# A gated graph network: taken sums in their own buffer, the new state's transposes and store after r, the closing network half a group later

### Which function is being tuned?

```python
def step(h, Wl):                       # h: 6250 x 256, five times
    m = h @ Wl
    agg = segment_sum(m[src], dst)
    gi, gh = agg @ w_ih.T + b_ih, h @ w_hh.T + b_hh
    r = sigmoid(ir + hr); z = sigmoid(iz + hz)
    ng = tanh(in_ + r * hn)
    return (1.0 - z) * ng + z * h
y = relu(relu(concat[h, x] @ l0_w.T + l0_b) @ l1_w.T + l1_b)   # then layernorm(x + y)
```

### Which lines change?

`agg_row` and `agg_t` move into `wt`, the buffer for the round's combined weight, which is idle during the gates. In `round_of`, the gates of a place come ahead of the transposes of the one behind, which move from n = 0 to n = 1, after r's product; with them ScalarE's row and state copies and the store. r's product waits for the transposed sums only after its first two old-state matmuls. Two waits are new, on the step of `u` and on the addition of the place before, since the waits for the new state no longer imply them; both semaphores start at 1. In the last round, hid moves from n = 0 to n = 1 and `y` between n's and z's products (`between`); xt's and x3's transposes go to n = 0 of the next half-turn, the deviation, proj and their DMA to n = 3, the load of `xs` to n = 0 ahead of `take`.

```diff
-        agg_row, agg_t = dd[0:LANES].rearrange("p s n -> p (s n)"), ng
+        agg_row, agg_t = wt[0:LANES, 0, :], wt[:, 1, :].rearrange("p (s n) -> p s n", s=2)
...
                     for n, (weight, of) in enumerate(pairs):
+                        if n == 2 and s == 0 and turned is not None:
+                            pe.wait_ge(agg_t_ok, turned)
...
                 if n == 0:
+                    pe.wait_ge(u_step, place + 1)
                     product(h_b, 2, [(w_hh, old), (w_hh, old)])
                     pe.wait_ge(taken, place + 1)
+                    pe.wait_ge(u_ok, place + 1)
...
                 if n == 1:
-                    pe.wait_ge(agg_t_ok, place + 1)
-                    product(r_b, 0, [(w_hh, old), (w_hh, old), (w_comb, sums), (w_comb, sums)]).then_inc(rh_ps, 1)
+                    product(r_b, 0, [(w_hh, old), (w_hh, old), (w_comb, sums), (w_comb, sums)], place + 1)\
+                        .then_inc(rh_ps, 1)
                 if n == 2:
                     product(n_b, 2, [(w_comb, sums), (w_comb, sums)])
+                    between()
...
-                            if n == 0 and turn.has(b, 1):
+                            if now is not None:
+                                gates(turn, n, b, now)
+                            if n == 1 and turn.has(b, 1):
                                 pe.wait_ge(new_ok, turn.place(b, 1) + 1)
...
-                            if n == 0 and back is not None:
-                                act.wait_ge(rows_ps_ok, turn.place(b, 1) + 1)
                             if n == 0 and now is not None:
                                 take(turn, b, now)
-                            if n == 0 and back is not None:
-
+                            if now is not None:
+                                gate(turn, n, b, now)
+                            if n == 1 and back is not None:
+                                act.wait_ge(rows_ps_ok, turn.place(b, 1) + 1)
                                 act.wait_ge(stored[1 - odd], (turn.pair - 2) * 16 + 16)
...
-                        if n == 1 and turn.has(b, 1):
+                        if n == 2 and turn.has(b, 1):
                             step = Steps(dve, y_step, turn.place_in_round(b, 1) * 2)
...
+            dve.sem_inc(u_step, 1)
+            dve.sem_inc(u_ok, 1)
```

More of the change, by code:

```diff
@@ L1784, in _, with product @@
         def _(pe):
-            def product(b, gate, pairs, first=True, end=True):
+            def product(b, gate, pairs, turned=None):
                 for s in range(2):
@@ L1839, in _, with gates @@
             sums = [agg_t[:, k, 0:LANES] for k in range(2)]
-            def gates(turn, n, b, col, rnd):
+            def gates(turn, n, b, col, between=lambda: None):
                 place = turn.place(b)
@@ L1883, in _, with output @@
             combine(LAST)
+            def output(turn, b):
+                pe.wait_ge(hid_ok, turn.place_in_round(b, 1) + 1)
+                if turn.has(b, 2):
+                    pe.wait_ge(x3t_ok, turn.place_in_round(b, 2) + 1)
+                for k in range(2):
+                    last = pe.matmul(y_ps[0:LANES, :], hid[:, k, 0:LANES], K["l1_t"][:, k, :],
+                                     start=(k == 0), stop=(k == 1))
+                last.then_inc(y_ps_ok, 1)
             def last_body(turn):
@@ L1891, in last_body @@
                             near_half(turn, b, n, LAST)
+                        if n == 2 and now is None and back is not None:
+                            output(turn, b)
+                        if now is not None:
+                            gates(turn, n, b, now, between=lambda: output(turn, b) if back is not None else None)
                         if n == 0 and back is not None:
+                            if turn.first == 2:
+                                pe.wait_ge(loaded, 16 * 5)
+                            if turn.has(b, 2):
+                                pe.wait_ge(y_step, turn.place_in_round(b, 2) * 2 + 1)
+                            pe.wait_ge(xs_in[1 - odd], (turn.i - 2) * 16 + 16)
+                            pe.transpose(xt_ps[:, 0:LANES], xs[:, 1 - odd, :], K["ident"][0:LANES, 0:LANES])\
+                                .then_inc(xt_ps_ok, 1)
+                        if n == 0 and turn.has(b, 2):
+                            if back is None:
+                                pe.wait_ge(y_step, turn.place_in_round(b, 2) * 2 + 1)
+                            pe.wait_ge(x3_ok, turn.place_in_round(b, 2) + 1)
+                            pe.transpose(x3t_ps[:, 0:LANES], x3[:, odd, :], K["ident"][0:LANES, 0:LANES])\
+                                .then_inc(x3t_ps_ok, 1)
+                        if n == 1 and back is not None:
                             pe.wait_ge(xt_ok, turn.place_in_round(b, 1) + 1)
@@ L1902, in last_body @@
                             last.then_inc(hid_ps_ok, 1)
[L1903 to L1909, removed]
+                        if n == 3 and turn.has(b, 2):
                             pe.wait_ge(x3t_ok, turn.place_in_round(b, 2) + 1)
@@ L1916, in last_body @@
                                 .then_inc(proj_ps_ok, 1)
[L1917 to L1934, removed]
                     for part in turn.parts(b):
@@ L2181, in last_body @@
                             norm.moments(dve, y[:], turn.place_in_round(b, 1))
-                        if n == 2 and turn.has(b, 1):
+                        if now is not None:
+                            gate(turn, n, b, now)
+                        if n == 3 and turn.has(b, 1):
                             if turn.has(b, 3):
```

61 lines of the change are left out of this document (29 added, 32 removed).

### What does the profiler show before the change?

How to read it: one execution, slowest core, us unless ns; L and a number is a source line. 1 busy time by engine, 2 the same in 40 slices (tenths; PEclk the granted TensorE clock), 3 DMA queues, 4 the chain that set the end, 5 groups by cost and what they waited for, 6 DMA issues and landing times. The chain is left out here.

```text
span 9217.0 us, 161192 instructions
## 1 busy us (share of the span) xinstructions
PE 6321.3 (69%) x36545; PEld 5422.1 (59%) x36546; DVE 5538.1 (60%) x13908; ACT 2573.6 (28%) x6583; POOL 6496.5 (70%) x7005
## 2 busy tenths in 40 slices
PE   0000255543444598878887888888887888879998
PEld 0000233332333487767777777767776777768887
DVE  9999444433444466646664566546664666546666
ACT  4223111112333121111112111211111333346665
POOL 1777777776777777757775777757775766657776
PEclk9955566665555699989998999989998999989999
DMA  4000222212222344424442444344443444212223
GB/s 150 7 7 18 63 80 78 77 56 69 59 60 59 99 143 137 138 83 144 137 140 79 147 137 138 110 119 139 138 136 88 133 121 122 76 47 65 64 63 54
DMA packets 428099, 870.70 MB, mean 94 GB/s; under 512 B 117433, under 2 KB 229680, under 8 KB 427349
## 3 DMA queue, kind: packets, MB, share of 16 engines
q0 software_dynamic: 269952, 615.62, 24.8%
q10 hardware_dynamic: 122250, 189.76, 6.1%
q1 hardware_dynamic: 35529, 61.49, 2.1%
HBM read 763.02 MB, written 103.40 MB: 94 GB/s over the span
## 5 line engine op out<-in xcount | busy, mean ns | idle before, releaser
L1027 POOL DMA_INDIRECT rows<-state_table,rec x3440 | 3270.1, 951 | 1344.9 <-issue 1213.5
L1100 PE MATMUL l_prod<-rows,onehot 128*125 x10728 | 2619.3, 397 | 1285.4 <-SPq L1041 504.3
L1141 DVE TENSOR_TENSOR agg<-agg,l_prod 125x256 f32 (+2 forms) x5364 | 2036.1, 380 | 2135.3 <-PE l_prod L1100 1043.8
L1100 PEld LDWEIGHTS l_prod<-rows,onehot 128*125 128x125 f32 x10728 | 1999.2, 222 | 1713.0 <-issue 1525.0
L2306 POOL DMA_INDIRECT w_area<-xcol_table,l_slots x832 | 785.3, 944 | 355.5 <-issue 250.2
L1027 POOL DMA_INDIRECT rows<-rel_table,rec x782 | 738.7, 945 | 258.0 <-issue 237.7
L1027 POOL DMA_INDIRECT rows<-in_x_dram,rec x782 | 738.7, 945 | 253.9 <-issue 231.6
L1835 PE MATMUL l_prod<-l_sources,rec 125*125 125x256 f32 x3000 | 693.6, 382 | 21.2 <-DMA rec<-dense_table 20.4
L474 POOL DMA_INDIRECT slots_table<-rec_stage,row_stage x528 | 552.1, 1046 | 161.8 <-issue 143.4
L1835 PEld LDWEIGHTS l_prod<-l_sources,rec 125*125 125x125 f32 x3000 | 562.3, 189 | 116.6 <-DMA rec<-dense_table 25.8
L1790 PE MATMUL l_rh<-state,w_area 128*128 x4000 | 614.1, 289 | 19.0 <-ACT l_ng L1960 19.0
(11 more groups left out here) (428 smaller groups left out, 10158.4 us busy)
## 6 DMA issues: line engine op xcount, KB each, us to landing
rec<-dense_table ACTq DMA_DIRECT2D x125, 732.4 KB
rows<-state_table,rec POOLq DMA_INDIRECT x3440
l_sources<-state_table ACTq DMA_DIRECT2D x125, 250.0 KB
rel_table<-l_relrow ACTq DMA_DIRECT2D x50, 500.0 KB
state_table<-l_row ACTq DMA_DIRECT2D x200, 125.0 KB
dense_table<-late_rec SPq DMA_DIRECT2D x50, 366.2 KB
w_area<-xcol_table,l_slots POOLq DMA_INDIRECT x832
rows<-in_x_dram,rec POOLq DMA_INDIRECT x782
```

The costliest lines, as they stand in the source:

```text
L1027: pool.indirect_dma_start(out=K["rows"][:, r, 0:width], out_offset=None, in_=table, in_offset=bass.IndirectOffsetOnAxis(ap=K["rec"][:, wor ...
L1100: last = pe.matmul(slots[k][0:LANES, 0:width], K["onehot"][:, h % ONEHOTS, k, :], rows[:, bass.ds(at[k], width)], start=True, stop=True)
L1141: dve.tensor_tensor(into, into, of, ALU.add).then_inc(S.added, 1)
```

### What were the times without the change?

| | |
|---|---|
| median of 3 runs | 9221.34 us |
| the profiled execution | 9218.77 us, span 9217.0 us |
| mean granted TensorE clock | 0.842 |
| PE, DVE, ScalarE, POOL busy | 6321.3, 5538.1, 2573.6, 6496.5 us |
| from the first round's products (L1943) to the fourth layer | 3134.7 to about 8138 us |

### Did it help?

| | before | after |
|---|---|---|
| median of 4 runs each | 9221.28 us (9219.21 to 9234.48) | 9069.45 us (9056.25 to 9073.26) |
| profiled execution, span | 9218.77, 9217.0 | 9073.26, 9071.5 |
| rounds 1 to 4 | 3883.2 | 3766.5 |
| last near stretch | 986.3 | 962.6 |
| last tail | 134.2 | 128.1 |

A forecast was written before the change was run, and what follows sets the result against it. POOL's gathers were taken to bound the first four near stretches, and chained places the tails. Savings of 119 + 68 + 12 = 199 us gave 9019.8, with 2.6 for the median 9022 us; range 8960 to 9118.

The forecast's parts named there:

- step a: Tails of rounds 1 to 4: own buffer and later transposes make a place 8.2 us instead of 12.8, saving 119 us.
- The rival of half clock: Tails: the shorter gap doesn't keep PE at 2.4 GHz, a place takes about 12 us; 9113 us, chance 0.11.
- b, c: Gated rounds: new waits on PE cost 0 us; row store behind r costs 0, at most 12 us in the tails.
- The rival with z queued behind the store: First four rounds: ScalarE's z sigmoid waits for the row store, making the kernel slower, 9358 us at 2 us beyond; chance 0.04.
- d: Last near stretch: closing network half a group later, half-turns 19.7 us on average instead of 21.47, saving 68 us.
- the gathers' rival: Last near stretch reaches the pace of POOL's gathers, bound 104 us saved there; 8986 us in all, chance 0.11.
- The rival that ScalarE's queue eats all 68: Last round: pair load, xs and colrow ahead of take on ScalarE cancel the 68 us; 9090 us, chance 0.14.
- The last tail: Last round's tail: a place takes 15.1 us instead of 16.8, saving 12 us over seven places; bounds -10 and 30.
- The table load: Last round on ScalarE: a load priced at 1.28 us without drain; the skill's 2.66 us would lose 8 of the 12.

The follow-up runs named there:

- experiment 5: The changed kernel, but r waits for the transposed sums ahead of all its 16 products instead of the last 12; 9105.0 us.
- experiment 1: The changed kernel with the load of xs in the last round moved from ahead of take to behind hid's relu; 9002.88 us.
- experiment 2: The changed kernel with the next pair's load in the last round moved behind take, xs left ahead of it; 9020.83 us.
- Experiment 6: The kernel of experiment 1, with proj's copies and colrow's transfer also moved behind hid's relu of the next half-turn; 8969.72 us.
- experiment 3: The changed kernel with the last round's closing network in the order of the kernel before, gated rounds as changed; 9103.79 us.

### Why was the prediction right, and where a term was off?

**The tails** (step a): 119 forecast for rounds 1 to 4, 117 measured. That the two are so close is in part luck. The tails alone saved 125 us, 31 each where 29.8 were forecast, and the near stretches took 8.3 us more where 0 was. In the experiments' traces the near stretches take 3509.3 to 3512.6 us, 1 to 4 more than before, so most of the 8.3 is what traces differ by. A place takes 7.8 us and not 8.2, mostly because take follows the second tanh after 0.1 us where 0.35 was allowed for the column's load. The seventh transposes still wait 3.44 us for the new state, as in the earlier trace rows, since nothing follows them. The clock was kept, as assumed, but the reason given (gaps of 1.4 us do nothing) was too simple: in experiment 5 a gap of 1.5 to 1.6 us with one of 0.46 right behind it went with the lower clock in most places. The rival of half clock (9113) was nearer than its 0.11 made it look: without the split of r the kernel takes 9105 us.

**New waits and row store** (b, c): 0 forecast, and close to that was measured. One of the new waits shows, for u's step, once in each of the four tails (3.0 us in all):

```profile
4954.03 1.15 PE L1792 MATMUL l_rh<-state,w_area 128*128 x8 [0.76 <-DVE l_u L2121]
```

PE then stands 0.57 us for take instead of 1.5, so that the place is no longer for it (7.87 us). POOL waits 4.9 us in round 2's near stretch for freed rows, nearly as before (4.0), and in the tail, the tightest place, the store's issue ends 1.36 us before z's sigmoid starts (4030.51, 4031.87). The rival with z queued behind the store needed 1.2 us beyond the margins; it isn't near.

**The closing network in the last near stretch** (d): 68 forecast, 24 measured; this is the term that was mis-sized. The mechanism is the one put down: DVE's wait for z goes, and on half-turns without a pair's load 19.2 us were forecast and 19.4 measured. (The 21.47 that the forecast started from was one half-turn; the average was 21.36, some 4 us less over 40.) On the others "take is some 1.1 us late ... leave DVE to wait about 1 us" made 20.2; 22.2 were measured. Take was late by somewhat more than was said (1.57 us later against the dense add than on the other half-turn, for 1.1), but its price was not 1 us: PE stood 1.00 us for it and 1.41 more, two register loads in it, one after the other, which made the 11 undisturbed half-turns 21.2, 1.8 us over the others and nearly twice the 1.0 forecast; and on 8 of 19 PE fell to half clock behind that, 2.4 us more on each. Per 20 such half-turns that is 20 us and 20 us, 40 of the 44 that are missing. Experiments 1 and 2 show it: with either transfer behind take the slow half-turns go to 19.8. With xs moved the near stretch has saved 84 us against the kernel before, more than the 68 forecast and less than the 104 of the gathers' rival. The rival that ScalarE's queue eats all 68 was right in its mechanism, and overstated by the fast half-turns.

**The last tail**: 12 forecast, 6 measured. 15.1 us a place were built from a list of ScalarE's steps; it takes 16.2 (takes from 7878.47 to 7959.52, five places). From the deviation's end (7939.89) to take (7942.93) are 3.04 us, 3.0 in the list. The difference is PE's clock: transposes, r and hid take 5.83 and 6.27 us in two places (from 7927.27 and from 7943.39 to n's products), where the same records take 3.6 in a half-turn at full clock (from 7599.18, and 7602.73 to 7605.85), so half clock costs 2.2 to 2.7 us a place and not 1.3. Experiment 6 takes both transfers out of that chain and gets 10.9.

**The table load.** The last tail shows a load from 7938.31 of 1.28 us, and the square root that needs it at 7939.60. The Trainium skill (ScalarE: Activation LUTs, What ACT_TABLE_LOAD costs) adds a drain of about as long again; this trace has none behind the load, nor ahead of it (the tanh ends at 7938.29), and the choice to go by the row held.

Sum: 117 + 24 + 6 and -1 from the ends make 145.5 of 199 in the profiled execution. The measured time lies in the range, but between the forecast (9022) and the rival of ScalarE's queue (9090): the tails came as forecast, and less than half of the last round did.

### What carries over to other kernels?

When work is moved on a queue, price the moved instructions by what now stands behind them: here one DMA issue with its register load, 1.3 us ahead of a copy that feeds PE, cost 67 us, more than the step it belonged to had saved. A wait of 1 us is not a loss of 1 us where the engine that waits also has its register loads uncovered and a clock to lose. Before putting a small product early for the time it hides, or leaving it out, look at what it does for TensorE's idle gaps.

### What did the runs show of the hardware?

- Short gaps of PE were not harmless, and not fatal either. In the last near stretch PE stood 1.00 us and, after 0.65 us of work, 1.41 us (7619.84, 7621.90) in every half-turn with a pair's load: on 8 of 19 the products behind ran at half clock, on 11 they did not. Nor did they on the 19 between, with one gap of up to 1.3 us (1.14 at 7600.91). In the kernel after's tails a gap of 1.50 to 1.59 us a place left a clock of 1.00 in a window from 4020 to 4058 and let one place of round 2 fall to 1.2 GHz (4980.85 less 4971.43 is 9.42 us). With another 0.46 us right behind it (experiment 5) four of the first five distances in round 1 are those of a fallen clock. Which property of the gaps decides was not tried by itself and stays open.
- The last near stretch varied in its number of half-clock half-turns from trace to trace (962.6, 958.3, 957.7 and 956.5 us in four kernels that have the same code there but for r's split): some 6 us are noise of that kind. Rounds 1 to 4 differ as much: 3758.4 to 3766.5 us in five kernels with the same code there (after, experiments 1, 2, 3 and 6), with none to two falls of the clock among the places of a tail. A difference under some 8 us between two traces of these kernels can't be put down to an edit.
- An engine's register loads and DMA issues show as idle time ended by nothing: ScalarE has 3.04 us ahead of take without a pair, 4.55 with it. One register load took 0.47 us on ScalarE and 0.48 to 0.51 on PE, and the whole step that loads xs, from its first register instruction to the end of the issue, 1.31 us (7617.88 to 7619.19).
